# Expert stage with scaled rows scattered to token order, contiguous combine, and edge units written out

## The edit

In the edge convolution all 100 units are written out in one pass of the outer loop, with constant offsets. The index copy is gone: each gather reads its column of `src_t`, and waits for its own ring buffer. TensorE's `weights` of the next unit are put between the `sums` of this one; VectorE's two products of 3 x 64 are one of 3 x 2 x 64, and its order of work is new. In the last layer there are 56 blocks, all written out; each slot row is 8 words wider and carries the number of its output row and its gate weight; `adjacency` fills both parts of the empty slots; TensorE reads the expert's number into a register one block ahead; the block's result is multiplied by the gate weight and scattered by GpSimd to row 2 x node + choice of `y_rows`, with a ring of four buffers; `combine` loads `y_rows` in 13 contiguous loads, adds the two rows of a node and `x_rows`, and stores the output group by group. Of the ten loads of expert weights (16.4 MB), three are issued in the norm phase and seven behind the router's own weight load, where all ten were issued in the norm phase. The core of the diff:

```diff
 TOP = 2
-NBLK = (NP * TOP + E1 * 127) // 128
-NBLK += NBLK % 2
+NBLK = (N * TOP + E1 * 127) // 128
+XW = D + 8
+YROWS = NP * TOP + NBLK * 128
...
-                phase(dispatch, sems, sb, bank, x_rows, mean_var, rstd, picked, slot_i, expert_i, x_slots)
-                phase(expert_swiglu, sems, sb, bank, ident, expert_i, x_slots, y_slots, w13, w2, w_in)
-            phase(combine, sems, sb, x_rows, slot_i, weight, y_slots)
-        store_rows(nc, sems, x_rows, out)
+                          lambda sp: load_experts(sp, A, w13, w2, w_in, 0, 3))
+                    phase(route, "r1", A, sems, sb, bank, xt, False, E1, ("rw1",), (), None, picked, weight,
+                          lambda sp: load_experts(sp, A, w13, w2, w_in, 3, EXPERT_LOADS))
+                phase(dispatch, sems, sb, bank, x_rows, mean_var, rstd, picked, weight, slot_i, expert_i, x_slots)
+                phase(expert_swiglu, sems, sb, bank, ident, expert_i, x_slots, y_rows, w13, w2, w_in)
+            phase(combine, sems, sb, x_rows, y_rows, out)
 
...
-                sp.wait_ge(zeros, START + 1)
-                sp.dma_start(x_slots.rearrange("(b p) d -> p b d", p=128),
+                sp.wait_ge(zeros, START + 3)
+                sp.dma_start(x_slots[0:NBLK * 128, 0:D].rearrange("(b p) d -> p b d", p=128),
                              no_rows[:, :].rearrange("p (o d) -> p o d", o=1).broadcast_to((128, NBLK, D))).then_inc(slots_out, 16)
+                sp.dma_start(x_slots[0:NBLK * 128, D:].rearrange("(b p) d -> p b d", p=128), no_id[:, :, :]).then_inc(ids_out, 16)
                 with sp.Fori(0, NM) as g:
...
-                        its = count(pool, reg)
-                        for b in range(2):
-                            wait_alone(pool, p_done, ((its + i) * 2 + b) * UC - UC, passed)
-                            nc.gpsimd.tensor_copy(idx[:, b, :], src_t[:, bass.ds(i * ITC + b * UC, UC)])\
-                              .then_inc(idx_ready, 1)
-                            wait_alone(pool, idx_ready, (its + i) * 2 + b + 1, passed)
-                            for j in range(UC):
-                                nc.gpsimd.indirect_dma_start(
-                                    out=rows[b * UC + j][:, :], out_offset=None, in_=h_dram,
-                                    in_offset=bass.IndirectOffsetOnAxis(ap=idx[:, b, j:j + 1], axis=0),
-                                ).then_inc(gathered[b * UC + j], 16)
-                    pool.reg_add(reg, reg, NIT)
+                    chunks, = at_round(pool, regs, per_round)
+                    for n in range(NCH):
+                        pool.wait_ge(p_done, chunks + n + 1 - ITC)
+                        pool.sem_inc(passed, 1)
+                        nc.gpsimd.indirect_dma_start(
+                            out=rows[n % ITC][:, :], out_offset=None, in_=h_dram,
+                            in_offset=bass.IndirectOffsetOnAxis(ap=src_t[:, n:n + 1], axis=0),
+                        ).then_inc(gathered[n % ITC], 16)
+                    next_round(pool, regs, per_round)
 
...
+                    hidden(0)
+                    for j in range(UC):
+                        weights(0, j)
+                    hidden(1)
+                    for q in range(NU):
+                        if q + 2 < NU:
+                            hidden(q + 2)
+                        for j in range(UC):
+                            sums(q, j)
+                            if q + 1 < NU:
+                                weights(q + 1, j)
+                            if j == 1 and q:
+                                turn(q - 1)
+                    turn(NU - 1)
...
+                        x, w = rows[n % ITC], p_w[j][0:EC, :]
+                        slots = prod[:, q % 2, j, :].rearrange("p (s u) -> p s u", u=MUL)
+                        pair, pairs = (EC, 2, MUL), (EC, 3, 2, MUL)
+                        xs0 = x[:, 0:MUL].rearrange("p (o u) -> p o u", o=1).broadcast_to(pair)
+                        xs1 = x[:, MUL:D].rearrange("p (c o u) -> p c o u", c=3, o=1).broadcast_to(pairs)
+                        w_cd = w[:, 2 * MUL:4 * MUL].rearrange("p (o a u) -> p o a u", o=1, a=2).broadcast_to(pairs)
+
+                        nc.vector.tensor_tensor(slots[:, 0:2, :], xs0, w[:, 0:2 * MUL].rearrange("p (a u) -> p a u", a=2), ALU.mult)
+                        nc.vector.tensor_tensor(slots[:, 2:8, :].rearrange("p (c a) u -> p c a u", a=2), xs1, w_cd, ALU.mult)\
+                          .then_inc(p_done, 1)
+
...
+                    for q in range(NU):
+                        if q + 1 < NU:
+                            products(q + 1, 0)
+                            products(q + 1, 1)
+                        if q + 2 < NU:
+                            one_hots(q + 2)
+                            split(q + 2)
+                        if q + 1 < NU:
+                            products(q + 1, 2)
+                        if q:
+                            add(q - 1)
+                        if q + 1 < NU:
+                            products(q + 1, 3)
...
+                    for c in range(TOP):
+                        ins = nc.vector.tensor_scalar(xn[:, t % 4, c, 0:D], x_rows[:, t, :], mean_var[:, t, 0:1], rstd[:, t:t + 1],
+                                                      ALU.subtract, ALU.mult)
+                    ins.then_inc(staged, 1)
+
...
+                for n in range(NBLK):
+                    sp.wait_ge(xt_mm, START + n - RING + 1)
+                    sp.wait_ge(id_done, START + n - RING + 1)
+                    sp.dma_start(x_b[:, n % RING, :], x_slots[n * 128:(n + 1) * 128, :]).then_inc(x_in[n % RING], 16)
+
+            @block.gpsimd
+            def _(pool):
+                for n in range(NBLK):
+                    pool.wait_ge(y_done, START + n + 1)
+                    nc.gpsimd.indirect_dma_start(
+                        out=y_rows, out_offset=bass.IndirectOffsetOnAxis(ap=id_i[:, n:n + 1], axis=0),
+                        in_=y_b[:, n % RING, :], in_offset=None).then_inc(y_out[n % RING], 16)
+                for b in range(RING):
+                    pool.wait_ge(y_out[b], (NBLK - b + RING - 1) // RING * 16)
...
+                fetch(0)
+                fetch(1)
+                turn_x(0)
+                turn_x(1)
                 pe.wait_ge(w_in, EXPERT_LOADS * 16)
...
+                for n in range(1, NBLK):
+                    up(n)
+                    down(n - 1)
+                    if n + 1 < NBLK:
+                        fetch(n + 1)
+                        turn_x(n + 1)
...
+                    dve.wait_ge(y_out[n % RING], n // RING * 16)
+                    dve.wait_ge(id_done, START + n + 1)
+                    nc.vector.tensor_scalar(y_b[:, n % RING, :], p_y[:, 0:D], w_s[:, n:n + 1], None, ALU.mult).then_inc(y_done, 1)
...
+def combine(nc, sems, sb, x_rows, y_rows, out):
+
+    CT = 2
+    groups = [(t, min(t + CT, NT)) for t in range(0, NT, CT)]
+    pair_done, x_done, stored, *loaded = sems("m_pair", "m_x", "m_stored", *(f"m_loaded{g}" for g in range(len(groups))))
     with ExitStack() as ctx:
-        rows = [sb(ctx, f"rows{j}", [RT, D]) for j in range(GT * 2)]
+        y = sb(ctx, "y", [RT, NT, TOP, D])
         with nc.Block() as block:
-            @block.gpsimd
-            def _(pool):
-                for t in range(NT):
-                    for c in range(2):
-                        j = t % GT * 2 + c
-                        pool.wait_ge(added, START + (t - GT) * 2 + c + 1)
-                        nc.gpsimd.indirect_dma_start(
-                            out=rows[j][:, :], out_offset=None, in_=y_slots,
-                            in_offset=bass.IndirectOffsetOnAxis(ap=slot_i[:, t, c:c + 1], axis=0),
-                        ).then_inc(gathered[j], 16)
+            @block.sync
+            def _(sp):
+                for g, (a, b) in enumerate(groups):
+                    r = RT if b < NT else LASTROWS
+                    sp.dma_start(y[0:r, a:b, :, :], y_rows[a * RT * TOP:(b * RT - RT + r) * TOP, :].rearrange("(t p c) d -> p t c d", p=r, c=TOP))\
+                      .then_inc(loaded[g], 16)
 
             @block.vector
             def _(dve):
-                for t in range(NT):
-                    for c in range(2):
-                        j = t % GT * 2 + c
-                        dve.wait_ge(gathered[j], t // GT * 16 + 16)
-                        dve.wait_ge(added, START + t * 2 + c)
-                        nc.vector.scalar_tensor_tensor(out=x_rows[:, t, :], in0=rows[j][:, :], scalar=weight[:, t, c:c + 1],
-                                                       in1=x_rows[:, t, :], op0=ALU.mult, op1=ALU.add).then_inc(added, 1)
+                for g, (a, b) in enumerate(groups):
+                    r = RT if b < NT else LASTROWS
+                    dve.wait_ge(loaded[g], START + 16)
+                    nc.vector.tensor_tensor(y[0:r, a:b, 0, :], y[0:r, a:b, 0, :], y[0:r, a:b, 1, :], ALU.add).then_inc(pair_done, 1)
```

(214 more changed lines are left out.)

265 lines of the change are left out of this document (91 added, 174 removed).

## The computation

```python
# edge convolution, per edge e with source s and destination d
w = (silu(edge_attr_8 @ fc_w0 / sqrt(8)) @ fc_w1) / 8          # 50000 x 256: wA, wB, wC, wD
midA, midB = wA * h0[s] * sh0, wB * h0[s] * sh1                # sh0, sh1: the 4 edge attributes
midC, midD = wC * h1[s] * sh0, wD * (h1[s] . sh1) / sqrt(3)
y[d] += [midA, midD, midB, midC]                               # segment sum over the destinations
...
# layer-1 experts, on the normed rows
top_p, top_i = top_k(softmax(xn @ router_w.T), 2); gate = top_p / sum(top_p)
x += sum_c gate[:, c] * (silu(xn @ w1[top_i[:, c]].T) * (xn @ w3[top_i[:, c]].T)) @ w2[top_i[:, c]].T
```

## The kernel as it stood

| what | before |
|---|---|
| median of three runs | 4519.82 us |
| the profiled execution's own time | 4521.28 us |
| its span in the trace | 4519.3 us |
| TensorE busy / VectorE busy | 3862.2 us (85%) / 2448.8 us (54%) |
| ScalarE busy / GpSimd busy | 1415.0 us (31%) / 773.6 us (17%) |
| mean granted TensorE clock | 0.947 of full speed |
| indirect gathers of the edge convolution | x400, 1255 ns each |
| blocks of the last expert stage | 58 |
| bytes moved | 301.30 MB |

### Profiler output for the unedited kernel

One profiled execution on the slowest core, in us unless ns is written; L12 is line 12 of the kernel. 1 busy time (PEld: TensorE's weight loads), 2 busy tenths in 40 slices (PEclk: granted clock), 3 DMA queues, 4 the chain that ended last, 5 costly groups with the idle time before them and its releaser, 6 DMA issues. The chain is left out here.

```text
span 4519.3 us, 67888 instructions
## 1 busy us (share of the span) xinstructions
PE 3862.2 (85%) x19391; PEld 3109.2 (69%) x19392; DVE 2448.8 (54%) x5104; ACT 1415.0 (31%) x3481; POOL 773.6 (17%) x698
## 2 busy tenths in 40 slices
PE   3888769999999999999968996889999982499992
PEld 1444438989899898989957884477777772366661
DVE  7766475565555555555546555377777753122222
ACT  0123212121211212121114443377777721133330
POOL 0000000000000000000002000177777711300004
PEclk9999889999999999999979998999999995799996
DMA  3123212223223222322202100133333314100003
GB/s 105 35 57 75 85 37 82 84 68 94 72 83 93 70 86 71 90 76 83 85 10 75 31 28 26 39 80 81 80 79 81 80 32 151 57 30 28 29 29 92
DMA packets 316530, 301.30 MB, mean 67 GB/s; under 512 B 101815, under 2 KB 295292, under 8 KB 315737
## 3 DMA queue, kind: packets, MB, share of 16 engines
q1 hardware_dynamic: 259973, 230.81, 17.5%
q0 software_dynamic: 56000, 64.78, 5.3%
q10 hardware_dynamic: 404, 3.68, 0.2%
HBM read 244.91 MB, written 53.84 MB: 66 GB/s over the span
## 5 line engine op out<-in xcount | busy, mean ns | idle before, releaser
L940 PE MATMUL bank<-a_wide,parts 128*128 128x448 f32 x4200 | 872.3, 367 | 0.0
L940 PEld LDWEIGHTS bank<-a_wide,parts 128*128 128x128 f32 x4200 | 785.7, 188 | 77.6 <-issue 10.6
L2065 POOL DMA_INDIRECT rows<-h_dram,idx x400 | 502.0, 1255 | 184.7 <-POOL idx L2061 92.1
L2179 ACT ACTIVATE hot<-eq,ea 125x80 f32<-125x80 f32 x1600 | 412.9, 349 | 3.1 <-DVE eq L2233 3.1
L900 POOL TENSOR_TENSOR nf_g<-nf,nf_g 128x896 fp32r<-128x896 f32 x42 | 94.7, 2255 | 1620.9 <-ACT nf_g L1100 1620.9
L1008 DVE CAST a_wide<-a_cols 128x2240 fp32r<-128x2240 bf16 x210 | 274.3, 1323 | 141.4 <-PE bank L940 141.4
L949 PE MATMUL bank<-nf_g,whh 128*128 128x448 f32 x1512 | 337.3, 367 | 0.0
L949 PE MATMUL bank<-msg,wc 128*128 128x448 f32 x1512 | 336.4, 366 | 0.0
L2102 PEld LDWEIGHTS bank<-prod,hot 125*80 125x80 f32 x2400 | 296.6, 151 | 53.7 <-issue 1.2
L2102 PE MATMUL bank<-prod,hot 125*80 125x128 f32 x2400 | 329.4, 274 | 0.0
L738 DVE TENSOR_SCALAR hot_at<-iota_at,edge_at,tile_at 125x1000 f16 x516 | 255.6, 543 | 129.4 <-PE bank L774 81.3
(11 more groups left out here) (358 smaller groups left out, 5476.7 us busy)
## 6 DMA issues: line engine op xcount, KB each, us to landing
a_cols<-a_dram SPq DMA_DIRECT2D x210, 560.0 KB, 4.0
a_dram<-a_cols SPq DMA_DIRECT2D x16, 1250.0 KB, 8.0
w<-in_w SPq DMA_DIRECT2D x4, 2728.0 KB
deg_bc<-deg_dram SPq DMA_DIRECT2D x42, 224.0 KB, 3.2
gate_bc<-gate_dram SPq DMA_DIRECT2D x42, 224.0 KB, 3.2
x_slots<-no_rows SPq DMA_DIRECT2D x1, 7424.0 KB
x_b<-x_slots SPq DMA_DIRECT2D x58, 128.0 KB
y_slots<-y_b SPq DMA_DIRECT2D x58, 128.0 KB
```

The costliest lines, as they stand in the source:

```text
L940: ins = nc.tensor.matmul(p_msg[f][:, 0:GW], parts[:, m, c * HB + k, f * 128:(f + 1) * 128], a_wide[u % 2][:, k, :], start=(c == 0 and k == ...
L2065: nc.gpsimd.indirect_dma_start(out=rows[b * UC + j][:, :], out_offset=None, in_=h_dram, in_offset=bass.IndirectOffsetOnAxis(ap=idx[:, b, j ...
L2179: ins = nc.scalar.activation(hot[:, b, j, m, :], eq[:, b, j, :], ACT.Copy, scale=ea4[:, bass.ds(u * UC + j, 1), m:m + 1].rearrange("p a b ...
```

## Forecast, written ahead of the run

GpSimd's gathers were taken to pace the edge units, then TensorE, which is also nearly always busy in the expert blocks. Savings of 62 + 18 + 20 + 43 + 13 - 4 = 152 us gave 4368 us, range 4315 to 4430.

## Timing with the edit

The edit saved 3.9% of the run time.

The changed kernel takes 4343.4 us (median of four runs, 4339.94 to 4351.21) against 4523.37 us of the kernel before on the same chip: a ratio of 0.9606, with a 95% interval of 0.9584 to 0.9628. It is about 180 us faster. The two profiled executions have spans of 4343.2 and 4519.3 us, 176.1 us apart.

| stretch, from ... to ... | before | after | difference |
|---|---|---|---|
| start to the first edge matmul | 2939.3 | 2938.0 | -1.3 |
| edge units, to the first matmul of the closing part | 715.0 | 626.8 | -88.1 |
| closing part, to the start of the last norm | 69.4 | 69.4 | 0.0 |
| norm, to the start of the router | 41.3 | 27.2 | -14.1 |
| router, to the start of the dispatch | 46.5 | 41.3 | -5.2 |

The account below looks back on a forecast made before the run.

Parts of the forecast that it names:

- The main step: Edge units: GpSimd's gathers set the pace; without the index copy their pitch falls from 1.75 to about 1.56 us.
- Edge units: Edge convolution: 6.4 us a unit, 0.6 us less, over 100 units about 62 us saved.
- the next step: Edge units: TensorE is the next limit, 180 us busy for 28.5 units, 6.3 us a unit.
- Blocks of the expert stage: Last layer: two blocks fewer give 18 us; fetching the expert's number ahead gives 0.35 us for 56 blocks, 20 us.
- Combine: After the last block's result: about 30 us of overlapped loads and stores plus some 13 us, 43 us less than 86.
- Weight loads: Norm and router: expert weight loads were issued until 3763 us, past the norm's end; router starts some 13 us earlier.
- Extra work: Wider slot rows, longer chain of small dispatch steps and extra fill of the slots cost about 4 us.
- The way to the other side: Written-out edge units and blocks: instructions arrive too slowly, each loses over 1 us, about 4540 us; slower had 0.04.
- the new order of TensorE's work: Edge units, less extreme case: it may add stalls and leave the edge stage unchanged, near 4430 us; no separate chance.

## Afterwards

### Why the prediction was right

The prediction was 4368 us (4315 to 4430), 152 us of gain; measured were 4343.4 us and 180. The main cause of the gain is that GpSimd no longer copies the indices of the edge gathers. GpSimd set the pace of the edge units, and with its code alone changed in the kernel before, the edge units fell from 715.0 to 628.3 us, where the whole change reached 626.8; with the copy and its wait put back into the changed kernel they took 708.9 us. The main step held; two others did not, the size of a unit after the change and the reason for shorter expert blocks.

- **Edge units, foreseen 62 us, measured 88.** That the gathers set the pace and the wait for the copy would go was right: a gather with its gap takes 1.54 us now, where 1.56 were foreseen. Mis-sized was the next step, that TensorE would then hold the unit at 6.3 us and the unit end at 6.4. It ended at the gathers' own pitch, 4 x 1.54 = 6.16 us, where a unit before took 7.05 us. The 6.3 us were matmul busy time, 180.0 of 200 us. With only GpSimd's code changed and TensorE's as before, the whole unit took 6.13 us, less than that. The weight loads show 5.2 us a unit in both kernels (148.2 of 200 us in units of 7.05 us, 170.7 of 200 in units of 6.13). So the matmul time held some 0.2 us that came with the waits and not from the work, and another 0.1 us was added as a margin. The Trainium skill ("Trainium Kernel Development and Optimization", section "Performance Expectations") says that matmul busy time is a poor measure of how near a kernel is to its limit, as matmuls are pipelined, and names the busy share of weight loads as a good one; this case's traces agree, with 6.3 and 6.1 us for the one and 5.2 and 5.2 us for the other.
- **Blocks of the expert stage, foreseen 38 us, measured 29.** Two blocks fewer gave the 18 us. The rest was foreseen as 20 us from reading the expert's number one block ahead, 0.35 us a block; measured were 0.19 us a block, 11 us. Here the mechanism was wrong too: with the number read where it is used in the written-out blocks, they kept their 8.93 us. That 11 of the 20 us came all the same, from something that goes with writing the blocks out, was luck.
- **Combine, foreseen 43 us, measured 40.5.** Foreseen were 30 us of moving at 300 to 382 GB/s and 13 us for barrier, last scatter and landings. From the first load to the last one landed it took 30.4 us, at 327 GB/s once the first group was there; the rest took 15.4 us, 9.6 ahead of the first load and 5.8 from the last load's landing to the end.
- **Weight loads, foreseen 13 us, measured 19.** The router starts 14.1 us earlier, as foreseen. Left out was that its own weights came late before, requested right behind 16.8 MB (16368 KB) of expert weights: its first matmul waited 7.3 us after the request and waits 2 us now, which is the other 5.2 us. (The text ahead of the prediction calls these loads 16.4 MB.)
- **Extra work, foreseen 4 us, measured about 2.5** in the dispatch. The fill of the slots' new part takes 17.8 us of the queue early in the kernel. The first column store behind it comes at 154.3 us instead of 152.4, and the first load of the phase that follows at 476.8 us instead of 473.9; the first edge matmul comes 1.3 us earlier than before, so phases with equal code vary by more than that.
- **The way to the other side,** instructions of the written-out units arriving too late, did not occur: TensorE has no gap in the units, and 0.27 us instead of 0.46 ahead of an expert block. Nor did the new order of TensorE's work add stalls: with the old order back, the edge units took 3.5 us more.

The sum of the misses is +26 - 9 - 2.5 + 6 + 1.5, about 22 us, and unchanged phases differ by a few us.

### What to carry to other kernels

When one engine issues all gathers of a pipeline, its own small helper instructions count in full: a copy of 0.20 us with a wait on its result took 0.83 us out of every unit, and let two other engines look as if they waited for each other. Before sizing what the next engine allows, take its work from a figure that does not stretch with waits, such as the weight loads or the same instructions in a stretch without gaps. Before paying for a prefetch, look whether what it hides is on the path at all: in the written-out blocks the read of the expert's number was not.

### What was not expected of the hardware

- **A table load in every block of the loop.** In the looped expert stage ScalarE loaded its function table once a block, 44 times from 4000 to 4400 us, 1283 ns each (56.5 us). In the written-out stage, with the same Silu and Copy, no load stands between 3900 and 4200 us. The Trainium skill ("ScalarE: Activation LUTs", section "What ACT_TABLE_LOAD costs") gives about 1283 ns for one; the trace agrees. ScalarE was idle there most of the time; whether these loads had a part in the 0.19 us a block is open. The lines view of the kernel before, 4000 to 4400 us:

```profile
L2532 ACT ACT_TABLE_LOAD x44 | 56.5, 1283 | 64.9 <-PE bank L2487 64.9
```

- **Two limits in one place.** After the change GpSimd's gathers (1.54 us each, four are 6.16 us, with no wait among them) and TensorE (200.00 us busy in 200) both fill the edge unit. The two lie within 0.1 us of each other: with only GpSimd's code changed, VectorE held up gathers between 2960 and 3100 us, with gaps of up to 0.4 us instead of 0.3, and the unit took 6.1 us there as well. Which of them would hold it if the other were made faster is open; no run took work from TensorE.
